# Spectral tower, last stage: fc1 in nine steps for four pairs of images, four pixel buffers, one fc2 bank

## The chip, the cores and the metric

The kernel runs on one core of a Trainium2 chip, in float32 throughout. The metric is the device time of one execution in microseconds. Three runs of the kernel before took 1894.09 to 1897.39 us, with a median of 1896.1 us. A profiled execution, taken apart from these, took 1897.62 us.

## The reference

The input has 64 images of 64 x 64 pixels with 3 channels. A first matmul lifts them to 32 channels. Four spectral layers follow: a 2-D FFT of which 20 x 20 modes are kept, a mixing of the channels mode by mode, the inverse FFT, plus a 1 x 1 convolution, then a Gelu. After that comes the head, which is what the change touches, and then a state-space scan with a gated projection and a feed-forward part with eight experts, each with a layer norm.

```python
# tok: 4 spectral layers, then the head
for sw, cw, cb in ((sw0, cw0, cb0), (sw1, cw1, cb1), (sw2, cw2, cb2), (sw3, cw3, cb3)):
    x1 = _spectral_conv(x, sw)                                 # keeps 20 x 20 modes
    x2 = jnp.einsum('bchw,oc->bohw', x, cw) + cb[None, :, None, None]
    x = _gelu(x1 + x2)
x = jnp.transpose(x, (0, 2, 3, 1))                             # 64 x 64 x 64 x 32
x = _gelu(x @ fc1_w + fc1_b)                                   # head, fc1: 32 -> 64
h = (x @ fc2_w + fc2_b)[..., 0]                                # head, fc2: 64 -> 1
# then
h = _layernorm(h + attn(h))                                    # conv, selective scan, gate
h = _layernorm(h + ffn(h))                                     # 64 -> 256 -> 8 experts
```

## The kernel before, in words

Images go in pairs (32 of them), and two pairs are one round q (QUADS = 16 rounds, p is 0 or 1). Each engine has its own program. They are kept in order by semaphores alone: an instruction waits until a counter has reached a value, and everything behind it on its engine waits too. A loop over rounds or pairs is written out once per engine.

The last spectral layer (`pe_front`, `act_front`, `dve_front`) leaves the pixels of each pair in device memory, `xt_dram`, as 128 x 2048 numbers. Partition 32a + c holds channel c of the pixels of group a. ScalarE issues these stores behind its Gelus (L471, L474). Then the head begins.

The head works on one pair at a time:

- The sync engine loads the pixels of a pair into one of two buffers, `xt_b[p]` (`load_head`, the DMA at L656). The load of a round waits until fc1 of the round before has read that buffer.
- TensorE computes fc1 in *fills*. A fill f = 4 dh + a, of 8 per pair, is two matmuls that contract the 32 channels of pixel group a. They go to the two 64-partition halves of one PSUM bank, with 512 columns each. `FILLS` packs them in three steps a pair: 3, 3 and 2 fills. The steps alternate between the four banks of ps_q (`Q_BANK`) and the four of ps_p (`P_BANK`), of which at most three are used (`pe_fc1`). Step n waits until the Gelu of step n - 2 has emptied its banks.
- ScalarE runs one Gelu for each step, with the bias of fc1, over all banks of the step at once (`act_fc1`, L718). It writes to `g_fc[p]`, of which there are two: one in px_buf for p = 0, and g_b for p = 1. The first Gelu of a pair waits (`reached(act, "pe_h", ...)`) until fc2 has read the pair before the last one, which lay in the same buffer.
- TensorE computes fc2 in two halves of 16 matmuls with 128 columns each (`pe_fc2`), over the 128 rows of the array in four column groups of 32. The result is 128 x 128 numbers in bank 3 of ps_q (p = 0) or of ps_p (p = 1): `FC2_BANK`. fc2 stands one pair behind fc1 in TensorE's program. The order within a pair is fc1 step 0, step 1, fc2 half 0 of the pair before, fc1 step 2, fc2 half 1 of the pair before (`pe_head_round`).
- VectorE adds the bias of fc2 and copies the result to `h_t` (`dve_head_out`, L726). fc2 of the pair that next uses the bank waits for this (`h_evac`).

In the profile a float32 matmul shows as two records, each with its own weight load. So a step of two fills shows as 8 records, a step of three as 12, and an fc2 half as 32. `mm` is a helper, so all matmuls of the layers and the head have the line L121. The tile names tell them apart: `ps_p` or `ps_q` `<-px_buf,fc` is fc1 when the shape is 32*64, and fc2 when it is 128*32. `px_buf` is the name of one large buffer that also holds `xt_b` and one half of `g_fc`. `z_buf` holds the convolution's input and the modes of the inverse transform during the layers, and scan data in the tail.

Of the kernel before, what the change touches and what calls it, by code (L numbers as in the profile page):

```python
# [8 lines left out]
ALU = mybir.AluOpType  # L9
# [21 lines left out]
def build_kernel(nc, t, out):  # L31
    with ExitStack() as ctx:
# [6 lines left out]
        def sem(name):  # L39
# [34 lines left out]
            "xt_store0", "xt_store1", "xt_load0", "xt_load1", "xb_load0", "xb_load1", "pe_cv",  # L74
            "pe_z", "z_dve", "z_act", "pe_f", "f_act", "pe_h", "h_evac",
# [47 lines left out]
        def first(i):  # L123
            return isinstance(i, int) and i == 0
# [516 lines left out]
        HEAD_LOADS = 3 * (QUADS + 1)  # L641

        FILLS = ((0, 3), (3, 3), (6, 2))
        FC1_BANKS, FC2_BANK = (Q_BANK, P_BANK), (Q_BANK[3], P_BANK[3])

        def fc1_step(q, p, n):
            return 6 * q + 3 * p + n

        def load_head(sp, q, p):

            if first(q):
                sp.wait_ge(s["pe_e"], pe_step(LAST - 1, QUADS, 3))
            else:
                sp.wait_ge(s["pe_f"], fc1_step(q - 1, p, 2) + 1)
            sp.wait_ge(s[f"xt_store{p}"], 16 * (QUADS * LAST + q + 1))
            sp.dma_start(xt_b[p], xt_dram[:, 2 * q + p, :]).then_inc(s[f"xb_load{p}"], 16)  # L656

        def pe_fc1(pe, q, p, n):

            reached(pe, "f_act", fc1_step(q, p, n) - 1)  # L660
            if n == 0:
                pe.wait_ge(s[f"xb_load{p}"], 16 * (HEAD_LOADS + q + 1))
            settle(pe)
            at, fills = FILLS[n]
            for f in range(at, at + fills):
                dh, a = f // 4, f % 4
                for x in range(2):
                    c = 512 * (2 * dh + x)
                    last = mm(pe, FC1_BANKS[(3 * p + n) % 2][f - at][64 * x:64 * x + 64, :],
                              fc1[32 * a:32 * a + 32, :], xt_b[p][32 * a:32 * a + 32, c:c + 512],  # L670
                              start=True, stop=True)
            last.then_inc(s["pe_f"], 1)

        def pe_fc2(pe, q, p, dh):

            pe.wait_ge(s["f_act"], fc1_step(q, p, 2) + 1)
            if dh == 0:
                reached(pe, "h_evac", 2 * q + p - 1)
            settle(pe)
            for u in range(4 * dh, 4 * dh + 4):  # L680
                for g in range(4):
                    last = mm(pe, FC2_BANK[p][32 * g:32 * g + 32, 0:128], fc2[:, 32 * u:32 * u + 32],
                              g_fc[p][:, 512 * u + 128 * g:512 * u + 128 * g + 128], start=(u == 0), stop=(u == 7))
            if dh:
                last.then_inc(s["pe_h"], 1)

        def pe_head_round(pe, q):

            for p in range(2):
                pe_fc1(pe, q, p, 0)  # L690
                pe_fc1(pe, q, p, 1)
                behind = (q, 0) if p else (None if first(q) else (q - 1, 1))
                if behind:
                    pe_fc2(pe, *behind, 0)
                pe_fc1(pe, q, p, 2)
                if behind:
                    pe_fc2(pe, *behind, 1)

        def pe_head(pe):

            pe.wait_ge(s["s3_dve"], TURNS * 4)
            pe.wait_ge(s["s3_act"], TURNS * 4)
            pe.wait_ge(s["x_ready"], X0 + 128 * 4)
            pe_head_round(pe, 0)
            with pe.Fori(1, QUADS) as q:
                pe_head_round(pe, q)
            for dh in range(2):
                pe_fc2(pe, QUADS - 1, 1, dh)

        def act_fc1(act, q):  # L710

            for p in range(2):
                for n, (at, fills) in enumerate(FILLS):
                    act.wait_ge(s["pe_f"], fc1_step(q, p, n) + 1)
                    if n == 0:
                        reached(act, "pe_h", 2 * q + p - 1)
                    src = (ps_q, ps_p)[(3 * p + n) % 2]
                    nc.scalar.activation(g_fc[p][:, 512 * at:512 * (at + fills)], src[:, 0:512 * fills], ACT.Gelu,  # L718
                                         bias=fc1_b[:, 0:1]).then_inc(s["f_act"], 1)

        def dve_head_out(dve, q, p):

            dve.wait_ge(s["pe_h"], 2 * q + p + 1)
            at = 128 * (2 * q + p)
            dst = h_t[:, at:at + 128] if isinstance(at, int) else h_t[:, bass.ds(at, 128)]
            nc.vector.tensor_scalar(dst, FC2_BANK[p][:, 0:128], h_bias[:, 0:1], None, ALU.add).then_inc(s["h_evac"], 1)  # L726
# [533 lines left out]
        def _(sp):  # L1260
# [33 lines left out]
            for p in range(2):  # L1294
                load_head(sp, 0, p)
            load_tail(sp)
            with sp.Fori(1, QUADS) as q:
                for p in range(2):
                    load_head(sp, q, p)
# [87 lines left out]
        def _(act):  # L1387
# [19 lines left out]
            with act.Fori(1, QUADS) as q:  # L1407
                act_fc1(act, q)
# [110 lines left out]
```

## Time and profile before

| what | value |
|---|---|
| median of three runs | 1896.1 us (1894.09 to 1897.39) |
| profiled execution, its own time | 1897.62 us |
| its span, first to last instruction | 1895.8 us |
| TensorE busy with matmuls | 1725.8 us, 91% |
| VectorE busy | 1061.6 us, 56% |
| ScalarE busy | 1054.3 us, 56% |
| mean granted clock of TensorE | 0.950 of 2.4 GHz |
| the head, 1421.4 to 1585.0 | 163.6 us: TensorE busy 162.97, ScalarE 128.94 |

The span is the time between the first and the last instruction of the profiled execution, and all places in the profile are given in microseconds from its start. The time outside it (1.8 us) is launch and end. The head takes 163.6 us, about a twelfth of the span. The granted clock is given as a share of full speed. It has two levels, 1.0 (2.4 GHz) and 0.5 (1.2 GHz), and a value between them is a mean over a stretch.

### The profile page before, as it was taken

The numbers are of one execution on the slowest core, as the hardware profiler recorded it, in microseconds if no ns is written. First come the engines' busy times: TensorE is split into PE (matmuls) and PEld (weight loads), VectorE is DVE, ScalarE is ACT, GpSimd is POOL, SyncE is SP. The second block draws the span as 40 slices with busy tenths as digits, with TensorE's granted clock in tenths as the row PEclk, the third lists the DMA queues.
The fourth block names the chain that finished last, engine by engine and source line by source line (L and its number), as shares of the span: only waits on it lengthen the run. The fifth ranks groups of instructions, "written<-read, shape, count | busy, mean of one in ns | idle before, by whom it ended". The sixth has DMA issues, their size and how long they took to land.

```text
span 1895.8 us, 151776 instructions
## 1 busy us (share of the span) xinstructions
PE 1725.8 (91%) x69154; PEld 1317.3 (69%) x69154; DVE 1061.6 (56%) x1697; ACT 1054.3 (56%) x1898; POOL 444.8 (23%) x641
## 2 busy tenths in 40 slices
PE   7799989997999889979998799799999998799695
PEld 5688878996888789978887799778874554222342
DVE  4466654554666545556665355556660004999658
ACT  3477764453777635446776344467777776333312
POOL 6233335001333250013332500133330000122000
PEclk9899998998999989989999799999998999899898
DMA  5355577662999966638999666379996651000001
GB/s 115 100 192 194 194 260 215 250 250 91 337 355 355 352 206 225 249 118 327 353 354 349 191 235 252 134 290 355 355 363 215 220 202 75 1 1 0 1 0 23
DMA packets 92574, 395.85 MB, mean 209 GB/s; under 512 B 29777, under 2 KB 46289, under 8 KB 46545
## 3 DMA queue, kind: packets, MB, share of 16 engines
q1 hardware_dynamic: 74064, 260.48, 39.7%
q10 hardware_dynamic: 18432, 134.23, 18.3%
q8 instruction: 63, 1.03, 0.2%
q14 instruction: 15, 0.11, 0.0%
HBM read 256.26 MB, written 138.41 MB: 208 GB/s over the span
## 4 chain that ended last, share of the span: by engine, by line
PE 79%; DVE 8%; issue 5%; POOL 3%; DMA 3%; ACT 1%; SPq 0%; DVEq 0%; ACTq 0%; POOLq 0%
PE ps_p L121 33%; PE ps_q L121 31%; PE ps_q L369 5%; PE ps_q L532 3%; PE ps_p L532 3%; DVE z_buf L1015 2%; DMA xt_scratch<-px_buf 2%; POOL px_buf L285 1%; PE ps_p L921 1%; POOL px_buf L1215 1%; DMA px_buf<-xt_scratch 1%; DVE px_buf L1010 1%; PE ps_p L883 1%; ACT px_buf L471 1%; DVE px_buf L1022 1%
## 5 line engine op out<-in xcount | busy, mean ns | idle before, releaser
L402 DVE COPY z_buf<-ps_q 128x512 f32<-128x512 f32 x384 | 242.4, 684 | 223.7 <-PE ps_q L121 223.6
L347 POOL COPY t_in<-modes 128x200 f32 (+1 forms) x264 | 134.2, 541 | 902.8 <-PE ps_q L369 510.2
L380 DVE COPY yt<-ps_q 64x320 f32<-64x320 f32 x528 | 255.0, 483 | 97.5 <-PE ps_q L369 92.0
L121 PE MATMUL ps_q<-tabs,yt 64*40 64x64 f32 x16384 | 272.8, 224 | 24.3 <-issue 9.0
L471 ACT ACTIVATE px_buf<-ps_p 128x512 f32<-128x512 f32 x512 | 264.5, 603 | 39.9 <-PE ps_p L121 36.4
L121 PE MATMUL ps_p<-tabs,z_buf 40*64 40x64 f32 x16384 | 272.2, 221 | 10.2 <-issue 10.2
L380 ACT COPY yt<-ps_q 64x320 f32<-64x320 f32 x528 | 222.6, 422 | 104.9 <-PE ps_q L369 100.3
L121 PEld LDWEIGHTS ps_q<-tabs,yt 64*40 64x40 f32 x16384 | 256.4, 119 | 31.9 <-issue 31.7
L121 PEld LDWEIGHTS ps_p<-tabs,z_buf 40*64 40x64 f32 x16384 | 253.8, 136 | 19.5 <-issue 10.8
L369 PEld LDWEIGHTS ps_q<-tabs,t_in 64*128 64x128 f32 x2640 | 96.2, 140 | 123.7 <-issue 123.7
L121 PE MATMUL ps_p<-tabs,px_buf 64*64 64x40 f32 x8064 | 141.8, 234 | 14.2 <-issue 14.2
L121 PEld LDWEIGHTS ps_p<-tabs,px_buf 64*64 64x64 f32 x8064 | 136.3, 144 | 15.9 <-issue 15.9
L402 ACT COPY z_buf<-ps_q 128x512 f32<-128x512 f32 x128 | 74.9, 585 | 125.2 <-PE ps_q L121 125.2
L121 PE MATMUL ps_q<-tabs,h_w 64*64 64x40 f32 x7680 | 125.5, 229 | 6.8 <-issue 6.8
L121 PEld LDWEIGHTS ps_q<-tabs,h_w 64*64 64x64 f32 x7680 | 119.5, 138 | 10.5 <-issue 7.1
L369 PE MATMUL ps_q<-tabs,t_in 64*128 64x64 f32 x2640 | 114.3, 230 | 12.6 <-POOL t_in L351 12.6
L1215 POOL TENSOR_TENSOR px_buf<-z_buf,modes 128x1024 f32<-128x1024 f32 x15 | 35.5, 2365 | 307.6 <-DVE z_buf L1015 271.4
L121 PE MATMUL ps_q<-px_buf,fc 128*32 128x128 f32 (+1 forms) x1536 | 94.8, 396 | 2.6 <-ACT px_buf L471 2.4
L121 PE MATMUL ps_q<-tabs,px_buf 64*64 64x40 f32 x4608 | 83.1, 235 | 14.1 <-issue 4.7
L351 POOL TENSOR_SCALAR t_in<-t_in 128x200 f32<-128x200 f32 x132 | 94.4, 715 | 0.1
L588 DVE COPY h_w<-ps_p 128x480 f32<-128x480 f32 x96 | 55.2, 575 | 68.8 <-PE ps_p L121 68.8
L121 PEld LDWEIGHTS ps_q<-tabs,px_buf 64*64 64x64 f32 x4608 | 78.5, 143 | 18.5 <-issue 18.4
(215 smaller groups left out, 2367.3 us busy)
## 6 DMA issues: line engine op xcount, KB each, us to landing
px_buf<-xt_scratch SPq DMA_DIRECT2D x182, 1024.0 KB, 6.0
xt_scratch<-px_buf ACTq DMA_DIRECT2D x128, 1024.0 KB, 5.2
z_buf<-xt_scratch SPq DMA_DIRECT2D x48, 1024.0 KB, 6.1
w_raw<-in_sw SPq DMA_DIRECT2D x16, 400.0 KB, 10.7
px_buf<-in_x SPq DMA_DIRECT2D x4, 768.0 KB, 8.1
xr_scratch<-z_buf SPq DMA_DIRECT2D x2, 768.0 KB, 7.8
xr_scratch<-g_b SPq DMA_DIRECT2D x2, 768.0 KB, 9.1
z_buf<-xr_scratch SPq DMA_DIRECT2D x64, 24.0 KB
```

What stands on the lines that cost most here:

```text
L121: return pe.matmul(*a, skip_group_check=True, **k)
L285: nc.gpsimd.tensor_copy(dst, src).then_inc(s["spread"], 1)
L347: nc.gpsimd.tensor_copy(turned[:, 0, :, :, r], src[:, :, :, r]).then_inc(s["t_in_ready"], 1)
L351: nc.gpsimd.tensor_scalar(turned[:, 1, :, :, 1], turned[:, 0, :, :, 0], -1.0, None, ALU.mult).then_inc(s["t_in_ready"], 1)
L369: last = pe.transpose(SLOT[v][r][:, 64 * k:64 * k + 64], t_in[rows, c:c + 128], ident[rows, rows])
L380: last = copy(dst[:, :, v].rearrange("p o (r x) -> p o r x", r=2), src[:, 16 * e:16 * e + 16, :, 0:KEPT // 2])
L402: return copy(z_px.rearrange("p (w o) -> p w o", o=CH)[:, :, c:c + 8], SLOT[half][e].rearrange("p (w o) -> p w o", o=8))
L471: nc.scalar.activation(xt_new[p][:, 512 * bank:512 * bank + 512], P_BANK[bank], ACT.Gelu).then_inc(s["x_ready"], 1)
L532: last = pe.transpose(dst, xt_b[p][rows, c:c + 128], ident[rows, rows])
L588: return copy(a_w[e].rearrange("p (m c) -> p m c", c=CH)[:, :, c0:c0 + cs], SLOT[n % 4][e][:, 0:40 * cs].rearrange("p (c m) -> p m c", m=40))
L1015: V.tensor_tensor_scan(scan_h[:, r], decay[:, r], scan_in[:, r], 0.0, ALU.mult, ALU.add).then_inc(s["scan_done"], 1)
L1215: nc.gpsimd.tensor_tensor(hc[:, r], scan_h[:, r], c_copy[n % 2], ALU.mult).then_inc(s["hc_pool"], 1)
```

## The change

Four pairs instead of two are one body of the loop (BODIES = 8 of them, index r; m is 0 to 3, the pair within the body). The 32 fills of a body are numbered through and packed in nine steps of 4, 3, 4, 3, 4, 3, 4, 3 and 4 fills. Steps with an even number use all four banks of ps_p, and steps with an odd number use three banks of ps_q. The ninth step and the first of the next body both use ps_p, and `pe_fc1` waits for all Gelus so far before step 0. Bank 3 of ps_q is the one fc2 bank for all pairs, so each fc2 waits for the copy of the pair just before it.

Steps 2, 4 and 6 contain fills of two pairs (7 | 8 to 10, 14 and 15 | 16 and 17, 21 to 23 | 24). Their Gelu is cut in two instructions at the pair's border, because `g_fc` still has two buffers in turn. The instruction that writes fill 8m first waits for fc2 of pair m - 2, as the first Gelu of a pair did before. `f_act` is counted once a step, behind its last instruction. `FILLED[m]` is the number of steps of the body after which pair m is complete (3, 5, 7, 9).

The pixels have four buffers, one for each m: `xt_b[0]`, `xt_b[1]` and the two halves of z_buf. The first loads into z_buf wait for the last inverse transform (`pe_px`), the others, as before, for the transforms of the third layer (`pe_e`). Later loads wait for the step that last read the buffer. On the sync engine the table for the tail is issued between the first two and the next two loads. VectorE's and GpSimd's programs stay as they were, but for the one bank.

```diff
--- before.py
+++ after.py
@@ -72,6 +72,7 @@
             "pe_c", "c_dve", "c_act", "spread_zero", "spread",
             "t_in_ready", "pe_s3", "s3_dve", "s3_act", "pe_e", "e_dve", "e_act", "pe_px", "pe_ph", "x_ready",
             "xt_store0", "xt_store1", "xt_load0", "xt_load1", "xb_load0", "xb_load1", "pe_cv",
+            "head_in0", "head_in1", "head_in2", "head_in3",
             "pe_z", "z_dve", "z_act", "pe_f", "f_act", "pe_h", "h_evac",
             "tail_in", "dve_step", "decay_zero", "pe_in", "conv_done", "uc_ready", "pe_delta",
             "v_ready", "e_ready", "sum_ready", "ln_ready", "a_ready", "delta_ready", "y_start",
@@ -638,92 +639,106 @@
 
 
 
-        HEAD_LOADS = 3 * (QUADS + 1)
-
-        FILLS = ((0, 3), (3, 3), (6, 2))
-        FC1_BANKS, FC2_BANK = (Q_BANK, P_BANK), (Q_BANK[3], P_BANK[3])
-
-        def fc1_step(q, p, n):
-            return 6 * q + 3 * p + n
-
-        def load_head(sp, q, p):
-
-            if first(q):
+        FILLS = ((0, 4), (4, 3), (7, 4), (11, 3), (14, 4), (18, 3), (21, 4), (25, 3), (28, 4))
+        STEPS, BODIES = len(FILLS), PAIRS // 4
+        FILLED = [max(n for n, (at, fills) in enumerate(FILLS) if at < 8 * m + 8) + 1 for m in range(4)]
+        FC1_BANKS, FC2_BANK = (P_BANK, Q_BANK), Q_BANK[3]
+        head_x = (xt_b[0], xt_b[1], z_buf[:, 0:2048], z_buf[:, 2048:4096])
+
+        def load_head(sp, r, m):
+
+            q, p = 2 * r + m // 2, m % 2
+            if not first(r):
+                sp.wait_ge(s["pe_f"], STEPS * (r - 1) + FILLED[m])
+            elif m < 2:
                 sp.wait_ge(s["pe_e"], pe_step(LAST - 1, QUADS, 3))
             else:
-                sp.wait_ge(s["pe_f"], fc1_step(q - 1, p, 2) + 1)
+                sp.wait_ge(s["pe_px"], 8 * PAIRS)
             sp.wait_ge(s[f"xt_store{p}"], 16 * (QUADS * LAST + q + 1))
-            sp.dma_start(xt_b[p], xt_dram[:, 2 * q + p, :]).then_inc(s[f"xb_load{p}"], 16)
-
-        def pe_fc1(pe, q, p, n):
-
-            reached(pe, "f_act", fc1_step(q, p, n) - 1)
-            if n == 0:
-                pe.wait_ge(s[f"xb_load{p}"], 16 * (HEAD_LOADS + q + 1))
-            settle(pe)
+            sp.dma_start(head_x[m], xt_dram[:, 4 * r + m, :]).then_inc(s[f"head_in{m}"], 16)
+
+        def pe_fc1(pe, r, n):
+
+            reached(pe, "f_act", STEPS * r + (n - 1 if n else 0))
             at, fills = FILLS[n]
             for f in range(at, at + fills):
-                dh, a = f // 4, f % 4
+                if f % 8 == 0:
+                    pe.wait_ge(s[f"head_in{f // 8}"], 16 * (r + 1))
+            settle(pe)
+            for f in range(at, at + fills):
+                m, dh, a = f // 8, f % 8 // 4, f % 4
                 for x in range(2):
                     c = 512 * (2 * dh + x)
-                    last = mm(pe, FC1_BANKS[(3 * p + n) % 2][f - at][64 * x:64 * x + 64, :],
-                              fc1[32 * a:32 * a + 32, :], xt_b[p][32 * a:32 * a + 32, c:c + 512],
-                              start=True, stop=True)
+                    last = mm(pe, FC1_BANKS[n % 2][f - at][64 * x:64 * x + 64, :], fc1[32 * a:32 * a + 32, :],
+                              head_x[m][32 * a:32 * a + 32, c:c + 512], start=True, stop=True)
             last.then_inc(s["pe_f"], 1)
 
-        def pe_fc2(pe, q, p, dh):
-
-            pe.wait_ge(s["f_act"], fc1_step(q, p, 2) + 1)
+        def pe_fc2(pe, r, m, dh):
+
+            p = m % 2
             if dh == 0:
-                reached(pe, "h_evac", 2 * q + p - 1)
-            settle(pe)
+                pe.wait_ge(s["f_act"], STEPS * r + FILLED[m])
+                reached(pe, "h_evac", 4 * r + m)
+                settle(pe)
             for u in range(4 * dh, 4 * dh + 4):
                 for g in range(4):
-                    last = mm(pe, FC2_BANK[p][32 * g:32 * g + 32, 0:128], fc2[:, 32 * u:32 * u + 32],
+                    last = mm(pe, FC2_BANK[32 * g:32 * g + 32, 0:128], fc2[:, 32 * u:32 * u + 32],
                               g_fc[p][:, 512 * u + 128 * g:512 * u + 128 * g + 128], start=(u == 0), stop=(u == 7))
             if dh:
                 last.then_inc(s["pe_h"], 1)
 
-        def pe_head_round(pe, q):
-
-            for p in range(2):
-                pe_fc1(pe, q, p, 0)
-                pe_fc1(pe, q, p, 1)
-                behind = (q, 0) if p else (None if first(q) else (q - 1, 1))
-                if behind:
-                    pe_fc2(pe, *behind, 0)
-                pe_fc1(pe, q, p, 2)
-                if behind:
-                    pe_fc2(pe, *behind, 1)
+        def pe_head_body(pe, r):
+
+            pe_fc1(pe, r, 0)
+            pe_fc1(pe, r, 1)
+            if not first(r):
+                pe_fc2(pe, r - 1, 3, 0)
+            pe_fc1(pe, r, 2)
+            if not first(r):
+                pe_fc2(pe, r - 1, 3, 1)
+            pe_fc1(pe, r, 3)
+            for m in range(2):
+                for dh in range(2):
+                    pe_fc1(pe, r, 4 + 2 * m + dh)
+                    pe_fc2(pe, r, m, dh)
+            pe_fc1(pe, r, 8)
+            pe_fc2(pe, r, 2, 0)
+            pe_fc2(pe, r, 2, 1)
 
         def pe_head(pe):
 
             pe.wait_ge(s["s3_dve"], TURNS * 4)
             pe.wait_ge(s["s3_act"], TURNS * 4)
             pe.wait_ge(s["x_ready"], X0 + 128 * 4)
-            pe_head_round(pe, 0)
-            with pe.Fori(1, QUADS) as q:
-                pe_head_round(pe, q)
+            pe_head_body(pe, 0)
+            with pe.Fori(1, BODIES) as r:
+                pe_head_body(pe, r)
             for dh in range(2):
-                pe_fc2(pe, QUADS - 1, 1, dh)
-
-        def act_fc1(act, q):
-
-            for p in range(2):
-                for n, (at, fills) in enumerate(FILLS):
-                    act.wait_ge(s["pe_f"], fc1_step(q, p, n) + 1)
-                    if n == 0:
-                        reached(act, "pe_h", 2 * q + p - 1)
-                    src = (ps_q, ps_p)[(3 * p + n) % 2]
-                    nc.scalar.activation(g_fc[p][:, 512 * at:512 * (at + fills)], src[:, 0:512 * fills], ACT.Gelu,
-                                         bias=fc1_b[:, 0:1]).then_inc(s["f_act"], 1)
+                pe_fc2(pe, BODIES - 1, 3, dh)
+
+        def act_fc1(act, r):
+
+            for n, (at, fills) in enumerate(FILLS):
+                act.wait_ge(s["pe_f"], STEPS * r + n + 1)
+                src = (ps_p, ps_q)[n % 2]
+                f = at
+                while f < at + fills:
+                    m, end = f // 8, min(at + fills, 8 * (f // 8) + 8)
+                    if f % 8 == 0:
+                        reached(act, "pe_h", 4 * r + m - 1)
+                    c = 512 * (f % 8)
+                    last = nc.scalar.activation(g_fc[m % 2][:, c:c + 512 * (end - f)],
+                                                src[:, 512 * (f - at):512 * (end - at)], ACT.Gelu,
+                                                bias=fc1_b[:, 0:1])
+                    f = end
+                last.then_inc(s["f_act"], 1)
 
         def dve_head_out(dve, q, p):
 
             dve.wait_ge(s["pe_h"], 2 * q + p + 1)
             at = 128 * (2 * q + p)
             dst = h_t[:, at:at + 128] if isinstance(at, int) else h_t[:, bass.ds(at, 128)]
-            nc.vector.tensor_scalar(dst, FC2_BANK[p][:, 0:128], h_bias[:, 0:1], None, ALU.add).then_inc(s["h_evac"], 1)
+            nc.vector.tensor_scalar(dst, FC2_BANK[:, 0:128], h_bias[:, 0:1], None, ALU.add).then_inc(s["h_evac"], 1)
 
         def view(buf, at, n=HALF):
             return buf[:, at:at + n]
@@ -1291,12 +1306,13 @@
                             load_back(sp, l, q, p, 2 * q + p)
                     for p in range(2):
                         load_back(sp, l, QUADS, p, None)
-            for p in range(2):
-                load_head(sp, 0, p)
-            load_tail(sp)
-            with sp.Fori(1, QUADS) as q:
-                for p in range(2):
-                    load_head(sp, q, p)
+            for m in range(4):
+                load_head(sp, 0, m)
+                if m == 1:
+                    load_tail(sp)
+            with sp.Fori(1, BODIES) as r:
+                for m in range(4):
+                    load_head(sp, r, m)
             load_bias_rows(sp)
             tail_store(sp)
 
@@ -1404,8 +1420,8 @@
             act_front(act, LAST)
             act.wait_ge(s["consts_in"], NCONST[0])
             act_fc1(act, 0)
-            with act.Fori(1, QUADS) as q:
-                act_fc1(act, q)
+            with act.Fori(1, BODIES) as r:
+                act_fc1(act, r)
             tail_act(act)
 
 
```

## Rows read from the trace of the kernel before

**Rows 1.** The page: busy time, share of the span and instructions of each engine.
```profile
PE 1725.8 (91%) x69154; PEld 1317.3 (69%) x69154; DVE 1061.6 (56%) x1697; ACT 1054.3 (56%) x1898; POOL 444.8 (23%) x641
```
**Rows 2.** Windows: length, busy us (instructions) by engine, PEclk, DMA share, GB/s.
```profile
1421.40:1585.00 163.60, 162.97 (x3072) 80.76 (x3072) 10.86 (x31) 128.94 (x97) 0.00 (x0) 0.97 0.57 207
1520.00:1560.00 40.00, 40.00 (x780) 20.08 (x780) 2.80 (x8) 32.21 (x25) 0.00 (x0) 1.00 0.60 214
1643.00:1787.00 144.00, 127.76 (x608) 38.74 (x605) 129.32 (x94) 49.65 (x49) 33.11 (x14) 0.96 0.00 1
1421.00:1430.00 9.00, 8.38 (x56) 2.13 (x56) 0.00 (x0) 5.45 (x5) 0.00 (x0) 0.51 0.67 262
```
**Rows 3.** Waits of the head, 1421 to 1586: total us, times, longest.
```profile
ACT px_buf L718 <- PE ps_q L121: 18.4, 17, 2.3
ACT g_b L718 <- PE ps_p L121: 15.3, 17, 0.9
PE ps_p L121 <- ACT g_b L718: 0.3, 1, 0.3
```
**Rows 4.** Timeline, weight loads of one pair (start us, duration, what), and one 28 pairs later.
```profile
1437.93 0.81 PEld L121 LDWEIGHTS ps_p<-g_b,fc 128*32 128x32 f32 x32 [0.81 <-issue]
1438.94 0.22 PEld L121 LDWEIGHTS ps_p<-px_buf,fc 32*64 32x64 f32 x12 [0.20 <-issue]
1440.82 0.81 PEld L121 LDWEIGHTS ps_q<-px_buf,fc 128*32 128x32 f32 x32 [0.81 <-issue]
1441.83 0.20 PEld L121 LDWEIGHTS ps_p<-px_buf,fc 32*64 32x64 f32 x8 [0.20 <-issue]
1442.85 0.81 PEld L121 LDWEIGHTS ps_q<-px_buf,fc 128*32 128x32 f32 x32 [0.81 <-issue]
1443.90 0.25 PEld L121 LDWEIGHTS ps_q<-px_buf,fc 32*64 32x64 f32 x12 [0.24 <-issue]
...
1577.69 0.22 PEld L121 LDWEIGHTS ps_p<-px_buf,fc 32*64 32x64 f32 x12 [0.20 <-issue]
```
**Rows 5.** Timeline: a convolution on four row groups, and a step of two fills.
```profile
1403.22 1.15 PE L121 MATMUL ps_p<-px_buf,conv_w 32*32 32x512 f32 x32
...
1441.83 1.09 PE L121 MATMUL ps_p<-px_buf,fc 32*64 32x512 f32 x8
```
**Rows 6.** Timeline: the Gelus of one pair and the first of the next.
```profile
1440.13 1.54 ACT L718 ACTIVATE g_b<-ps_p,fc_b 128x1536 f32<-128x1536 f32 x1 [0.93 <-PE ps_p L121]
1441.57 1.53 ACT L718 ACTIVATE g_b<-ps_q,fc_b 128x1536 f32<-128x1536 f32 x1
1442.99 1.11 ACT L718 ACTIVATE g_b<-ps_p,fc_b 128x1024 f32<-128x1024 f32 x1
1445.19 1.54 ACT L718 ACTIVATE px_buf<-ps_q,fc_b 128x1536 f32<-128x1536 f32 x1 [1.08 <-PE ps_q L121]
```
**Rows 7.** Groups by line, 1340 to 1896: the tail's Gelu over one bank.
```profile
L1182 ACT ACTIVATE px_buf<-ps_p,w_raw 128x512 f32<-128x512 f32 x16 | 11.0, 687 | 2.5 <-PE ps_p L883 2.3
```
**Rows 8.** Timeline: VectorE's copies behind the fc2 halves begun at 1437.93 and 1442.85.
```profile
1439.08 0.35 DVE L726 TENSOR_SCALAR h_t<-ps_p,h_bias 128x128 f32<-128x128 f32 x1 [4.63 <-PE ps_p L121]
...
1444.11 0.35 DVE L726 TENSOR_SCALAR h_t<-ps_q,h_bias 128x128 f32 x1 [4.68 <-PE ps_q L121]
```
**Rows 9.** Timeline: the end of the head.
```profile
1581.74 1.11 ACT L718 ACTIVATE g_b<-ps_p,fc_b 128x1024 f32<-128x1024 f32 x1
...
1582.97 1.72 PEld L121 LDWEIGHTS ps_p<-g_b,fc 128*32 128x32 f32 x64 [0.56 <-issue]
1583.00 1.95 PE L121 MATMUL ps_p<-g_b,fc 128*32 128x128 f32 x64 [0.32 <-ACT g_b L718]
```
**Rows 10.** Timeline: last inverse transform, first fc1 step, first two-fill step.
```profile
1418.82 0.24 PE L121 MATMUL ps_p<-tabs,z_buf 40*64 40x64 f32 x4
1421.49 1.15 PE L121 MATMUL ps_q<-px_buf,fc 32*64 32x512 f32 x6 [2.44 <-ACT px_buf L471]
...
1425.31 1.98 PE L121 MATMUL ps_q<-px_buf,fc 32*64 32x512 f32 x8
```
**Rows 11.** The line of the pixel loads, L656, 1430 to 1580.
```profile
DMA to landing us min/median/max: 4.7/4.8/5.6
```
**Rows 12.** Waits in the tail's scan, 1650 to 1780: total us, times, longest.
```profile
PEld ps_p L121 <- DVE px_buf L1022: 15.4, 13, 1.2
```

## The prediction

> **What bounds the kernel now.** I read the engine table, then the busy windows of the head (the stretch that the diff rewrites), then its waits, then its instructions in order of time. TensorE (PE) is busy 91% of the span [rows 1]. In the head it is busy all the time: 40.00 of 40 us in a stretch of steady state, at a granted clock of 1.00 (the 2.4 GHz level), while ScalarE (ACT) is busy 32.2 of 40 [rows 2]. The waits say the same from the other side: the Gelus sat idle 18.4 + 15.3 us for PE, while PE waited for a Gelu of the head once, 0.3 us, at its end [rows 3]. So PE bounds the head, and one pair of images costs what PE's program for it costs: from the first fc1 step of one pair (1438.94) to the same of the pair 28 later (1577.69) it is 138.75 us, 4.955 us a pair, 19.82 for four [rows 4].
>
> How the 4.96 is made up [rows 4]: steps 0 and 1 together 1.88 (1438.94 to 1440.82), an fc2 half 1.01, step 2 (two fills) 1.02, an fc2 half 1.05. A fill lies on one 32-row group of the array (group f % 4). Steps 0 and 1 are fills 0 to 5 and have to go twice through groups 0 and 1; step 2 goes once through groups 2 and 3. That is three passes a pair. A pass alone takes 1.02, two in a row 1.88, so 0.86 is the array's time and 0.16 the change from fc1 to fc2. I take 1.03 for an fc2 half.
>
> **What the change does to PE.** Four pairs have 32 fills in nine steps, and the groups of any step are distinct (step 2 has fills 7 to 10, groups 3, 0, 1, 2). So there are 9 passes for four pairs instead of 12. That four groups run side by side as two do is seen at the convolution: 32 records on all four row groups take 1.15 us, against 1.09 for the 8 records of a two-fill step [rows 5]. Weight loads come 0.22 us for 12 [rows 4], 0.018 each, two of them before a fill's first record; so 0.035 a fill, and a step of three alone costs 1.05, one of four 1.09 (bounds 1.02, as if the fills were free, and 1.15). PE's own work per body of four pairs: steps 0 and 1 together 1.91, steps 3 and 4 together 1.88, step 2, 6 and 8 at 1.09, steps 5 and 7 at 1.05, eight fc2 halves at 1.03: 17.4 us. Were PE still the bound, this would be a gain of 2.4 us a body.
>
> **What it does to ACT.** There were 12 Gelus for four pairs and there are 12: steps 2, 4 and 6 each cross from one pair to the next and are cut in two. Durations: 1.54 for 3 banks, 1.11 for 2 [rows 6], 0.69 for 1 bank (the hidden layer's Gelu with a bias [rows 7]); 0.424 a bank, so 1.96 for 4. Back to back one starts 0.10 before the last one's end (1440.13, 1441.57: 1.44 apart [rows 6]). Sum per body 32 banks x 0.424 + 12 x 0.16 = 15.5 us, as before. The Trainium skill warns of just this (TensorEngine Tiling (Array Packing), PSUM Bottleneck): speeding TensorE up by tiles does not speed up the evacuation, which may become the bottleneck. The rows disagree as far as it concerns throughput: 15.5 is still below 17.4.
>
> **The wait that takes over.** Neither sum decides. g_fc has two halves, so the Gelu that writes the first fill of pair m has to wait for fc2 of pair m - 2. Before, fc2 of pair i - 2 stood in PE's program ahead of pair i's step 0, and the wait was always met. Now the steps run ahead of pair borders, and fc2 stands behind. Fill 16 (pair 2) is in step 4, but fc2 of pair 0 stands behind steps 4 and 5. Queued behind the waiting Gelu are all later Gelus; and PE's step n waits for Gelu n - 2. I follow the chain through one body with these hand-overs: fc1 step's start to its Gelu 1.19 to 1.29 for three fills (1438.94 to 1440.13, 1443.90 to 1445.19 [rows 4, 6]), 1.25 taken; second fc2 half's start to the engine that waits for it 1.15 to 1.26 (1437.93 to 1439.08, 1442.85 to 1444.11 [rows 4, 8]), 1.20 taken; Gelu's end to PE 0.12 (1582.85 to 1582.97 [rows 9]).
> - Step 4 to step 6: PE does step 4 (1.09), fc2 half (1.03), step 5 (1.05) and starts the second half of fc2 of pair 0 at 3.17. Released at +1.20 = 4.37, the Gelu of fills 16 and 17 takes 1.11, +0.12: step 6 starts at 5.60. (ACT had been ready for it at 1.25 + 1.11 = 2.36 less overlap; PE idles from 4.20 to 5.60.)
> - Step 6 to step 8: the same with one bank left: 3.17 + 1.20 + 0.69 + 0.12 = 5.18.
> - Step 8 to step 0 of the next body: nine is odd, both use the P banks, so step 0 waits for the Gelu just before it: 1.25 + 1.96 + 0.12 = 3.33. PE's two fc2 halves of pair 2 cover it but for 0.18.
> - Step 0 to step 2: the Gelu of step 0: 1.25 + 1.96 + 0.12 = 3.33 (PE's work 2.94).
> - Step 2 to step 4: fills 8 to 10 wait for fc2 of the last body's pair 3, whose second half stands behind step 2: 1.09 + 1.20 + 1.54 + 0.12 = 3.95.
>
> Sum 21.39 us a body, against 19.82: +1.57, times 8 bodies +12.6 us. PE idles some 4 us in each body.
>
> **The rest.** The head begins at the low clock: 0.51 granted from 1421 to 1430 [rows 2], after PE had stood still 2.44 us [rows 10], and a two-fill step then takes 1.98 [rows 10]. This remains; but body 0 has no fc2 of a body before it, and PE partly waits anyway, so the loss is smaller: -0.6. Pixel loads: four buffers for two. A load lands 4.7 to 5.6 us after its issue [rows 11]; it had 5.6 (1438.30, at the end of step 2, to 1443.90), and PE never waited for it, so more room is worth 0. The two new buffers lie in z_buf and can be filled only when the last inverse transform is done (about 1419 [rows 10]); pixels 2 are wanted in step 4, some 9 us after 1421.5: landed by 1425 to 1429, cost 0, at most 2 once. fc2 has one bank: between pair m's last half and pair m + 1's first there is always an fc1 step, 1.05 or more, and the DVE's copy of 0.35 begins 0.1 to 0.2 after fc2's end [rows 8]: covered; without the cover 0.5 a pair. SP's queue: the tail's table is issued between head loads, as early as before. Total +12.
>
> The profiled execution took 1897.6 us outside a span of 1895.8, 1.5 above the median 1896.1 of the runs shown. 1897.6 + 12 = 1909.6; by the median 1908.
>
> **Bounds.** Four-fill steps at 1.02 or 1.15 move five places a body, -0.35 to +0.3; the hand-overs at their ends (1.19 or 1.29, 1.15 or 1.26) -0.3 to +0.3; the Gelu's end to PE, one row, twice as long +0.6 at worst, none -0.6. Not all together: +-0.6 a body, 1903 to 1913.
>
> **Rivals.**
> 1. *PE stays the bound.* For it: PE is full now, and three of twelve passes go. Then a body takes 17.4 and the time is 1896 - 8 x 2.4 = 1877. Without the reuse wait, but with the bank waits, the same chains give about 18.5 a body, 1885. It decides at the release of fills 16, 24 and 8: fc2 of the pair two back would have to be done when ACT comes to them, 2.26 us after step 4's start and not 4.37, and step 6 to 8 likewise. Against it: the order of PE's program, and each duration in it is seen. Chance 0.10.
> 2. *The waits are mostly covered* and the body comes to about 19.8: each handover at its short end and the reuse chain shorter by 1.5 us. 1896; chance 0.05.
> 3. *The clock falls in the gaps.* PE gets idle pieces of 1.4 and 1.0 us that it doesn't have now. The head's start shows the price of one episode of some 8 us: half of it, 4 us of PE's work, is lost at most, and the whole head (1421.49 to 1583.00 + 1.95 [rows 9, 10]) is 4.9 longer than 32 x 4.955, with its filling and draining in that; I take 3. Against it: in the tail's scan PE is busy 127.8 of 144 us, with waits of up to 1.2 us [rows 12], and the granted clock is 0.96 [rows 2]. One such episode in each body: 1908 + 8 x 3 = 1932. Chance 0.07. The Trainium skill speaks for this rival (TensorE: Matmul & The Clock Gate, A second HAM failure mode: psum-queue depth-cycling): micro-idles while cycling through PSUM banks can make the clock swing between its levels. By that rule the head's clock would come to lie well below 1.00; the scan's rows don't show it.
>
> **How the numbers follow.** The forecast has 0.78, 1908 us, own range 1903 to 1913. The range takes in most of rivals 2 and the beginning of 3: 1897 to 1918, leaving out rival 1 and full episodes. Slower by over 0.2% (3.8 us, what a measurement of this kernel can tell from no change): 0.85. Within: 0.05. Faster: 0.10.
>
> **What would show it.** PE's busy share in the head falls from 100% to about 81%; ACT's work stays near 129 us [rows 2], in a head of about 175 us. The Gelu of 128x1024 that reads ps_p in the second part of step 4 starts about 2 us after the one before it ends, and its releaser is PE's fc2; the next four-fill step starts 0.12 after its end. Body period 21.4. Wrong it is if the period is under 20, if PE has no gap before steps 6 and 8, or if the clock in the head is under 0.9.

## The result, and the profile after

| | median | runs | head in the profiled execution |
|---|---|---|---|
| before | 1896.3 us | 5, 1894.1 to 1897.4 | 163.5 us |
| changed | 1907.2 us | 5, 1906.0 to 1913.8 | 176.8 us |

The ratio is 1.0067, with a 95% interval of 1.004 to 1.0095. The change makes the kernel slower by 0.4 to 0.95%, 10.9 us by the medians. The forecast was 1908 us. The profiled execution of the changed kernel is one of the two long ones (1912.6 us), so the heads of the two profiled executions are compared here, and not their spans. The head is counted from its first fc1 matmul to the end of its last fc2: 1421.49 to 1583.00 + 1.95 before [rows 9, 10], and 1420.96 to 1595.82 + 1.95 after. That is 13.3 us more.

The first line of the page of the changed kernel, then the windows of the whole head, of its start, and of two bodies in steady state (length, busy us and instructions of PE, PEld, DVE, ACT, POOL, then granted clock, DMA share, GB/s), answer to [rows 1, 2]:

```profile
PE 1705.8 (89%) x69154; PEld 1308.3 (68%) x69154; DVE 1062.1 (56%) x1697; ACT 1056.6 (55%) x1898; POOL 445.7 (23%) x641
```
```profile
1420.90:1597.80 176.90, 146.07 (x3072) 75.99 (x3072) 10.88 (x31) 129.74 (x97) 0.00 (x0) 0.96 0.52 192
...
1420.00:1430.00 10.00, 7.57 (x64) 2.04 (x72) 0.00 (x0) 6.80 (x7) 0.00 (x0) 0.50 1.01 426
...
1480.00:1523.00 43.00, 35.46 (x776) 18.93 (x770) 2.81 (x8) 32.20 (x25) 0.00 (x0) 1.00 0.54 195
```

PE is no longer full: 35.46 of 43 us, at a clock that is still 1.00. ACT's work in the head is the same (129.7 against 128.9 us). No engine has more to do, and the head is longer all the same, so the time must be in waits. The waits of the head (engine and line, whom they waited for, total, times, longest) answer to [rows 3]:

```profile
ACT px_buf L730 <- PE ps_q L122: 16.0, 8, 2.7
PE ps_p L122 <- ACT g_b L730: 15.2, 22, 0.9
ACT px_buf L730 <- PE ps_p L122: 15.1, 9, 2.4
PE ps_p L122 <- ACT px_buf L730: 14.1, 16, 1.3
ACT g_b L730 <- PE ps_q L122: 13.9, 15, 1.5
...
PE ps_p L122 <- DMA z_buf<-xt_scratch: 0.9, 1, 0.9
PE ps_q L122 <- DVE h_t L741: 0.6, 1, 0.6
```

Before, ACT waited for PE, and PE for ACT only once, 0.3 us at the end. Now each waits for the other. The entries to read closely are the first and the fifth: Gelus that wait for PE's *ps_q*, 8 times and 15 times. The Gelus that show up there read ps_p, as the next rows show. A Gelu that reads ps_p and waits for a matmul into ps_q waits for fc2, whose bank is the fourth of ps_q. The counts fit too: fill 16 goes to px_buf once in each of 8 bodies, and fills 8 and 24 go to g_b, 7 and 8 times, since the first body has no pair before it for fill 8 to wait for. The stretch of one body in order of time, PE's weight loads first (a step of four fills has 16, or four rows that add up to 16 where two pixel buffers mix; an fc2 half has 32):

```profile
1484.82 0.27 PEld L122 LDWEIGHTS ps_p<-z_buf,fc 32*64 32x64 f32 x16 [1.14 <-issue]
...
1488.24 0.44 PEld L122 LDWEIGHTS ps_p<-px_buf,fc 32*64 32x64 f32 x16 [0.66 <-issue]
...
1491.79 0.27 PEld L122 LDWEIGHTS ps_p<-px_buf,fc 32*64 32x64 f32 x16 [0.65 <-issue]
...
1495.67 0.19 PEld L122 LDWEIGHTS ps_p<-px_buf,fc 32*64 32x64 f32 x5 [1.57 <-issue]
...
1496.75 0.81 PEld L122 LDWEIGHTS ps_q<-px_buf,fc 128*32 128x32 f32 x32 [0.81 <-issue]
1497.76 0.22 PEld L122 LDWEIGHTS ps_q<-z_buf,fc 32*64 32x64 f32 x12 [0.20 <-issue]
1498.79 0.81 PEld L122 LDWEIGHTS ps_q<-px_buf,fc 128*32 128x32 f32 x32 [0.81 <-issue]
1501.17 0.27 PEld L122 LDWEIGHTS ps_p<-z_buf,fc 32*64 32x64 f32 x16 [1.56 <-issue]
...
1504.29 0.81 PEld L122 LDWEIGHTS ps_q<-g_b,fc 128*32 128x32 f32 x32 [0.81 <-issue]
1506.24 0.27 PEld L122 LDWEIGHTS ps_p<-z_buf,fc 32*64 32x64 f32 x16 [1.14 <-issue]
```

And ACT's Gelus of the same body, which answer to [rows 6]:

```profile
1489.71 1.97 ACT L730 ACTIVATE px_buf<-ps_p,fc_b 128x2048 f32<-128x2048 f32 x1 [1.68 <-PE ps_p L122]
...
1494.02 1.54 ACT L730 ACTIVATE g_b<-ps_p,fc_b 128x1536 f32<-128x1536 f32 x1 [0.30 <-PE ps_q L122]
...
1496.91 1.11 ACT L730 ACTIVATE g_b<-ps_p,fc_b 128x1024 f32<-128x1024 f32 x1
1499.94 1.11 ACT L730 ACTIVATE px_buf<-ps_p,fc_b 128x1024 f32<-128x1024 f32 x1 [1.91 <-PE ps_q L122]
1500.95 1.53 ACT L730 ACTIVATE px_buf<-ps_q,fc_b 128x1536 f32<-128x1536 f32 x1
...
1505.44 0.69 ACT L730 ACTIVATE g_b<-ps_p,fc_b 128x512 f32<-128x512 f32 x1 [1.48 <-PE ps_q L122]
```

Step 4 begins at 1495.67. The Gelu of its first two fills runs from 1496.91. The Gelu of its other two stands still for 1.91 us and starts at 1499.94, 1.15 after the second fc2 half of pair 0 (1498.79). It ends at 1501.05, and step 6 begins at 1501.17. The whole chain lies open in five rows. Fill 24 does the same at 1504.29, 1505.44 and 1506.24.

### The profile page after: what moved, and what is told of

It is laid out like the page before. It is cut to its first block, busy times and chain, and to the rows that moved or that the text cites. A ratio compares the mean times of both kernels' runs of the same rounds, so it can differ in the third digit from the quotient of the medians.

```text
span 1910.8 us, 151593 instructions
## 1 busy us (share of the span) xinstructions
PE 1705.8 (89%) x69154; PEld 1308.3 (68%) x69154; DVE 1062.1 (56%) x1697; ACT 1056.6 (55%) x1898; POOL 445.7 (23%) x641
## 3 DMA queue, kind: packets, MB, share of 16 engines
q8 instruction: 66, 1.08, 0.2%
## 4 chain that ended last, share of the span: by engine, by line
PE 75%; DVE 8%; issue 6%; ACT 4%; POOL 3%; DMA 2%; SPq 0%; ACTq 0%; DVEq 0%; POOLq 0%
PE ps_p L122 31%; PE ps_q L122 30%; PE ps_q L370 5%; PE ps_q L533 3%; PE ps_p L533 3%; ACT g_b L730 2%; DVE z_buf L1030 2%; DMA xt_scratch<-px_buf 2%; POOL px_buf L286 1%; PE ps_p L936 1%; ACT px_buf L730 1%; POOL px_buf L1230 1%; DVE px_buf L1025 1%; PE ps_p L898 1%; ACT px_buf L472 1%
## 5 line engine op out<-in xcount | busy, mean ns | idle before, releaser
L122 PE MATMUL ps_q<-tabs,yt 64*40 64x64 f32 x16384 | 270.2, 223 | 25.5 <-issue 10.9
L741 DVE TENSOR_SCALAR h_t<-ps_q,h_bias 128x128 f32 (+1 forms) x32 | 11.2, 351 | 169.0 <-PE ps_q L122 169.0
L589 ACT COPY h_w<-ps_p 128x480 f32<-128x480 f32 x96 | 47.4, 494 | 78.1 <-PE ps_p L122 78.1
```

Source lines behind the costliest of these rows:

```text
L122: return pe.matmul(*a, skip_group_check=True, **k)
L589: return copy(a_w[e].rearrange("p (m c) -> p m c", c=CH)[:, :, c0:c0 + cs], SLOT[n % 4][e][:, 0:40 * cs].rearrange("p (c m) -> p m c", m=40))
```

## The experiments

The reason to test is that the two g_fc buffers, read late by fc2, hold ScalarE up. The rivals are the bank hand-over at the body's end, the cut Gelus, the one fc2 bank, the pixel loads and the clock. Ratios below are against the kernel before, run on the same chip as the experiment. There its medians were 1899.4 us for the first four, and 1899.9 for the last three. The changed kernel was not run again there, so comparisons with it go by the head and by the body in the profiles, one profiled execution each.

**Four g_fc buffers.** The wait is taken away by giving it nothing to wait for:

```diff
-        g_fc = (w_blk[:, 8192:12288], g_b[:, :])
+        g_fc = (w_blk[:, 8192:12288], g_b[:, :], modes[:, 0:4096], modes[:, 4096:8192])
...
-                        reached(act, "pe_h", 4 * r + m - 1)
+                        reached(act, "pe_h", 4 * r + m - 3)
```

One line more, not shown, holds ScalarE's first Gelu until GpSimd's last reads of modes are done; the profile shows no wait there.

> The changed kernel with four g_fc buffers for two (the two new ones in modes, which is free in the head), so that the Gelu of pair m waits for fc2 of pair m - 4. Theory (the reuse wait costs the time): a body falls from 21.4 us to about 18.6 (step 4 to 6 from 5.5 to about 4.2, step 6 to 8 from 5.1 to 4.2, step 2 to 4 from 3.9 to 3.5), in all 8 x 2.8 = 22 us less than the changed kernel, about 1886, and 10 faster than the kernel before. Rival (the bank hand-over from step 8 to step 0 and the cut Gelus cost it): the body stays at 21.4 or falls by under 0.5. Rival (PE bound): 17.4 a body, 1875.

Measured: 1884.9 us, ratio 0.9921 (0.9903 to 0.9939). The head is 154.9 us, 21.9 less than the changed kernel's; 22 were expected. Its steps of four fills in one body, and the two Gelus around the border of pairs 1 and 2:

```profile
1477.65 0.19 PEld L122 LDWEIGHTS ps_p<-px_buf,fc 32*64 32x64 f32 x5 [1.17 <-issue]
...
1481.78 0.23 PEld L122 LDWEIGHTS ps_p<-z_buf,fc 32*64 32x64 f32 x16 [0.20 <-issue]
...
1485.88 0.23 PEld L122 LDWEIGHTS ps_p<-z_buf,fc 32*64 32x64 f32 x16 [0.20 <-issue]
...
1489.28 0.40 PEld L122 LDWEIGHTS ps_p<-px_buf,fc 32*64 32x64 f32 x16 [0.67 <-issue]
```
```profile
1478.89 1.11 ACT L729 ACTIVATE g_b<-ps_p,fc_b 128x1024 f32<-128x1024 f32 x1
1479.91 1.11 ACT L729 ACTIVATE modes<-ps_p,fc_b 128x1024 f32<-128x1024 f32 x1
```

The second Gelu now follows the first after 1.02 us, with no idle time. Step 4 to 6 is 4.13 us (5.50 in the changed kernel), step 6 to 8 is 4.10 (5.07). The reuse wait is shown to be the cause: all else of the change stands, and the kernel is faster than before. The pure PE bound of 17.4 us a body isn't reached: the body is 18.65 on average over six. PE still waits for a Gelu before three steps of each body, here steps 0, 2 and 4, 1.16 us in all:

```profile
1489.31 1.25 PE L122 MATMUL ps_p<-px_buf,fc 32*64 32x512 f32 x16 [0.43 <-ACT modes L729]
...
1492.83 1.12 PE L122 MATMUL ps_p<-px_buf,fc 32*64 32x512 f32 x16 [0.41 <-ACT px_buf L729]
...
1496.30 0.66 PE L122 MATMUL ps_p<-px_buf,fc 32*64 32x512 f32 x4 [0.32 <-ACT g_b L729]
```

The median fell further below the kernel before (14.5 us) than the head did (8.6). The head of this profiled execution, which is the fastest of its five, also began at 1411, not at 1421: there the layers ahead of it took 10 us less. Why they did, and what the other four executions did, is not shown.

**The fc2 halves together.** The same wait, moved and not removed:

```diff
-                for dh in range(2):
-                    pe_fc1(pe, r, 4 + 2 * m + dh)
-                    pe_fc2(pe, r, m, dh)
+                pe_fc1(pe, r, 4 + 2 * m)
+                pe_fc2(pe, r, m, 0)
+                pe_fc2(pe, r, m, 1)
+                pe_fc1(pe, r, 5 + 2 * m)
```

> The changed kernel with PE's order alone altered: both fc2 halves of pair 0 stand behind step 4 and ahead of step 5, those of pair 1 behind step 6 and ahead of step 7. Same instructions and waits. Theory (the Gelu of fills 16 and 24 waits for the second half of fc2): each is released 1.05 us earlier, so step 4 to 6 falls from 5.5 to about 4.5 and step 6 to 8 from 5.1 to about 4.2, a body from 21.4 to about 19.5 to 19.9: 12 to 15 us less than the changed kernel, 1892 to 1896, even with the kernel before. Rivals (hand-over of banks, cut Gelus, low clock): no change from the changed kernel, or slower, because step 5 comes a microsecond later.

Measured: 1895.8 us, ratio 0.997 (0.9954 to 0.9986); the head 158.8 us. The body is 19.51 on average over six (1443.75 to 1560.82). In ACT's rows the two idle times before the Gelus of fills 16 and 24 shrink, from 1.91 to 0.74 and from 1.48 to 0.31, each by 1.17:

```profile
1493.16 1.11 ACT L731 ACTIVATE px_buf<-ps_p,fc_b 128x1024 f32<-128x1024 f32 x1 [0.74 <-PE ps_q L122]
...
1497.49 0.69 ACT L731 ACTIVATE g_b<-ps_p,fc_b 128x512 f32<-128x512 f32 x1 [0.31 <-PE ps_q L122]
```

Step 8 to 0 grows by 0.4 us in exchange, since step 7 and its Gelu come later. An order that costs no buffer gives back all that the change lost, and 0.3 us a body more (19.51 against 19.82 before). The head gained 4.7 us on the kernel before, but not all of that is the order's: its low clock at the start lasted about 3.4 us, against 10.2 before. The two experiments together name the place: it is the second fc2 half behind steps 5 and 7.

**One fc2 bank, alone in the kernel before.**

```diff
-        FC1_BANKS, FC2_BANK = (Q_BANK, P_BANK), (Q_BANK[3], P_BANK[3])
+        FC1_BANKS, FC2_BANK = (Q_BANK, P_BANK), (Q_BANK[3], Q_BANK[3])
...
-                reached(pe, "h_evac", 2 * q + p - 1)
+                reached(pe, "h_evac", 2 * q + p)
```

> The kernel before with bank 3 of ps_q for fc2 of every pair, each waiting for VectorE's copy of the pair just before: one part of the change alone. Theory: covered by fc1 steps 0 and 1 (1.88 us against 0.5 to 0.6), 0 us, but for 0.3 once at the end of the head, where fc2 of pair 31 follows fc2 of pair 30: 1896.5. Rival (the one bank costs): 32 x 0.5 = 16 us more.

Measured: 1897.9 us, ratio 0.999 (0.9969 to 1.001), the head 163.5 us as before. The one wait it adds, in the list of waits of its head:

```profile
PE ps_q L121 <- DVE h_t L726: 0.6, 1, 0.6
```

It comes once in 32 pairs, at the end of the head, where the kernel before had waited 0.3 for the last Gelu [rows 9]. The cover here is two fc1 steps, longer than the one step that the changed kernel has ahead of fc2 of pairs 1 and 2; but that kernel's own list above shows the same single wait of 0.6.

**Four g_fc buffers, two Gelus not cut.** With pairs 0, 1 and 2 side by side in modes, the Gelus of steps 2 and 4 need no cut:

```diff
-        g_fc = (w_blk[:, 8192:12288], g_b[:, :], modes[:, 0:4096], modes[:, 4096:8192])
+        g_fc = (modes[:, 0:4096], modes[:, 4096:8192], modes[:, 8192:12288], g_b[:, :])
...
-                    m, end = f // 8, min(at + fills, 8 * (f // 8) + 8)
-                    if f % 8 == 0:
+                    m, end = f // 8, min(at + fills, 24 if f < 24 else 32)
+                    m = (end - 1) // 8
+                    if m > (f - 1) // 8:
```

> The changed kernel with four g_fc buffers of which the first three lie in a row in modes, so that the Gelus of step 2 (fills 7 to 10) and step 4 (14 to 17) are one instruction each; only step 6 is still cut. Beside the run with four buffers and all three cuts it gives the price of a cut. Theory: 0.16 us of ScalarE a cut, on the path in part: body 18.3 to 18.6, 0 to 3 us less than that run, about 1884. Rival (cuts are what costs in the change): over 8 us less than that run.

Measured: 1889.3 us, ratio 0.9935 (0.9919 to 0.9951). The body is 18.57 against 18.65, so a cut costs 0.04 us where it stands on the path, a quarter of the 0.16 that it costs ScalarE. The head is 152.1, 2.8 less; 0.6 of that is the bodies, the rest its first body, where the low clock lasted about 7 us against almost 14. The medians of the two stand the other way round (1884.9 and 1889.3), but their intervals overlap and do not rank them. Cuts are not what the change costs.

**Two pixel buffers.** The other way round, to see what the four buffers do:

```diff
-        head_x = (xt_b[0], xt_b[1], z_buf[:, 0:2048], z_buf[:, 2048:4096])
+        head_x = (xt_b[0], xt_b[1], xt_b[0], xt_b[1])
...
+            if m >= 2:
+                sp.wait_ge(s["pe_f"], STEPS * r + FILLED[m - 2])
+            elif not first(r):
+                sp.wait_ge(s["pe_f"], STEPS * (r - 1) + FILLED[m + 2])
```

> The changed kernel with the two pixel buffers of before (pair 2 loads into the buffer of pair 0 when step 2 has read it, pair 3 into that of pair 1 after step 4, and so on). Theory: a load lands 4.8 us after its issue, and its issue is about 1.2 us after step 2's start, so step 2 to 4 grows from 3.9 to about 6.0 and step 4 to 6 from 5.5 to about 6.0; a body 21.4 + 2.6 = 24.0, 8 x 2.6 = 21 us more than the changed kernel, about 1928. Rival (loads were never close, as in the kernel before): no change.

Measured: 1946.7 us, ratio 1.0251 (1.0222 to 1.028), the head 207.1 us. The direction was right and the expected size too small: 30.3 us more in the head than the changed kernel has, where 21 were expected. Step 2 to 4 is near what was expected, 6.30 us (1476.51 to 1482.81) against 6.0. What I had not priced stands behind it, in PE's timeline and in the windows of the same place, the longest of the bodies:

```profile
1478.60 1.10 PE L122 MATMUL ps_q<-px_buf,fc 32*64 32x512 f32 x12
1482.84 2.01 PE L122 MATMUL ps_p<-px_buf,fc 32*64 32x512 f32 x16 [3.14 <-DMA px_buf<-xt_scratch]
...
1491.21 1.12 PE L122 MATMUL ps_p<-px_buf,fc 32*64 32x512 f32 x16 [1.33 <-ACT px_buf L730]
```
```profile
1482.80:1489.90 7.10, 7.04 (x92) 3.07 (x92) 0.00 (x0) 1.11 (x1) 0.00 (x0) 0.56 0.38 148
1489.90:1496.00 6.10, 4.17 (x92) 2.11 (x92) 0.70 (x2) 4.57 (x4) 0.00 (x0) 1.00 0.34 121
```

PE stood still for 3.14 us, waiting for the load. Then it ran 7 us at a granted clock of 0.56, mostly the 1.2 GHz level: the step of four fills took 2.01 and not 1.12. Step 4 to 6 grew to 8.37 us (1482.81 to 1491.18), against the 6.0 expected; a body takes 25.7 on average over five. Two bodies later almost the same stop left the clock alone:

```profile
1534.97 1.12 PE L122 MATMUL ps_p<-px_buf,fc 32*64 32x512 f32 x16 [3.05 <-DMA px_buf<-xt_scratch]
```
```profile
1525.20:1549.60 24.40, 17.64 (x384) 9.41 (x384) 1.35 (x5) 16.20 (x12) 0.00 (x0) 1.00 0.47 170
```

That body took 24.4 us, near the 24.0 expected, and its step 4 to 6 took 6.21. So the waits alone cost 3.0 us a body, 24 in eight bodies by this one, and the low clock about 6 more (an estimate: 30.3 less 24). The third rival of the prediction is real, but not with the gaps of this change: 1.33 and 0.90 us of standing still left the clock at 1.00 in all its steady bodies.

**Pixels of pairs 2 and 3 in g_b.** All four first loads can be issued ahead of the head (the fourth g_fc buffer moves to px_buf, not shown):

```diff
-        head_x = (xt_b[0], xt_b[1], z_buf[:, 0:2048], z_buf[:, 2048:4096])
+        head_x = (xt_b[0], xt_b[1], g_b[:, 0:2048], g_b[:, 2048:4096])
...
-            elif m < 2:
+            else:
                 sp.wait_ge(s["pe_e"], pe_step(LAST - 1, QUADS, 3))
-            else:
-                sp.wait_ge(s["pe_px"], 8 * PAIRS)
```

> The version with four g_fc buffers and the Gelus of steps 2 and 4 in one instruction, with the pixels of pairs 2 and 3 in g_b instead of z_buf (so that all four first loads can be issued before the head; the fourth g_fc buffer lies in px_buf). Theory: the body stays at 18.7; the wait of 0.9 us for the pixels in the first body goes, and with it some low clock: 1 to 2 us less than the version with z_buf, the head about 151 us, in all about 1887. Rival: nothing at the start hangs on the pixels, 0.

Measured: 1887.6 us, ratio 0.9937 (0.9917 to 0.9957), the body 18.57. A miss for the theory: about 151 us were expected for the head, and it is 154.1, 2.0 longer than with z_buf. There was no wait to take away: in the version with two Gelus not cut, which has z_buf and the same Gelus, PE waits for no pixels at all; the 0.9 us is a row of the changed kernel. The first two stretches of the head show where the 2.0 come from:

```profile
1416.40:1423.00 6.60, 5.99 (x50) 1.84 (x56) 0.00 (x0) 3.57 (x3) 0.00 (x0) 0.50 1.01 426
1423.00:1430.00 7.00, 6.49 (x76) 2.17 (x68) 0.00 (x0) 5.20 (x3) 0.00 (x0) 0.57 0.95 380
```

The clock stayed low for longer than in the version with z_buf, where the first 7 us are at 0.55 and the next 7 at 0.96. The first body took 22.0 us here and 19.8 there, which is more than the whole difference. With one profile each it is open whether the edit or the single execution made the low clock last. By the medians the two versions are the same.

**The order on top of four buffers.** For pair 0 both fc2 halves stand ahead of step 5, for pair 1 the order is the old one, and the rest is as in the run before this:

```diff
-                for dh in range(2):
-                    pe_fc1(pe, r, 4 + 2 * m + dh)
-                    pe_fc2(pe, r, m, dh)
+                pe_fc1(pe, r, 4 + 2 * m)
+                pe_fc2(pe, r, m, 0)
+                if m:
+                    pe_fc1(pe, r, 7)
+                pe_fc2(pe, r, m, 1)
+                if not m:
+                    pe_fc1(pe, r, 5)
```

> As the run with the pixels in g_b, and in addition both fc2 halves of pair 0 stand ahead of step 5 (pair 1 as before). With four g_fc buffers no Gelu waits for fc2, so by the theory the order is worth almost nothing now: body 18.5 to 18.7, 0 to 1.5 us less. Rival (the order of the fc2 halves is itself what gave the gain with two buffers): again some 10 us less.

Measured: 1889.0 us, ratio 0.9937 (0.9916 to 0.9957); the body is 18.28 over five, 0.29 less and below the 18.5 to 18.7 expected, the head 153.8. Ahead of these five PE once stood still for 1.27 us in the middle of fc2, at 1462.3, with no releaser in the profile; that is in the head and not in the bodies. With two buffers the order of both pairs gave 1.9 a body, with four that of one pair gives 0.3. The order mattered mostly for the wait; where the 0.3 come from is open.

## Why the prediction was right, point by point

The chain through one body, in us, each column read from a single body of its profile. The last two columns are the runs with four buffers and with the halves together:

| from step to step | forecast | changed | four g_fc | halves together |
|---|---|---|---|---|
| 4 to 6 | 5.60 | 5.50 | 4.13 | 4.33 |
| 6 to 8 | 5.18 | 5.07 | 4.10 | 3.90 |
| 8 to 0 | 3.33 | 3.42 | 3.40 | 3.86 |
| 0 to 2 | 3.33 | 3.55 | 3.51 | 3.65 |
| 2 to 4 | 3.95 | 3.88 | 3.48 | 3.89 |
| body | 21.39 | 21.42 | 18.62 | 19.63 |

- *PE bounds the head before; a pass costs 0.86, the change to fc2 0.16.* Right. A step of four fills before an fc2 half takes 1.08 (1495.67 to 1496.75), 1.09 was taken.
- *The wait of fills 16 and 24.* Right in place, price and releaser. Each is 0.1 cheaper than forecast: 0.05 is the hand-over (1.15, and 1.20 taken), the rest PE's steps ahead of it (1495.67 to 1498.79 is 3.12, and 3.17 taken).
- *Step 0 to step 2.* Too low by 0.22: the Gelu of step 0 starts 1.47 us after it (1488.24 to 1489.71), not 1.25. Steps 0 and 1 together took 2.09 (1488.24 to 1490.33), and 1.91 was taken. Step 0's weight loads stretch over 0.44 us there instead of 0.27; in the body that begins at 1445.44 they don't, and step 0 to 2 took 3.41. What makes them stretch is not shown. That the misses of the five stretches cancel to 0.03 in the sum is luck.
- *Fill 8 and the bank hand-over.* Right to 0.1. With four buffers three places keep the body at 18.6 and off 17.4: step 8 to 0 is 3.40, on 3.15 of PE's work, step 0 to 2 is 3.51, on 2.94, and step 2 to 4 is 3.48, on about 3.0 (an estimate: 2.09 to step 3, and a pass of 0.9). The third is no hand-over of banks but ScalarE itself: from the Gelu of step 0 on its Gelus run back to back until step 4 is released.
- *ACT's throughput.* Not the bound of the body; 129.7 us in a head of 176.8.
- *The first body.* Taken at -0.6, wrong in sign. The first four pairs took 22.4 us before (1421.49 to 1443.90) and 24.5 after (1420.96 to 1445.44): +2.1, where a steady body has +1.6. In it lie the 0.9 us for pixels 2 (bounded at 2, taken at 0) and a low clock that lasted longer, about 13.7 us against 10.2: at 1431.78 an fc2 half still took 1.83. The pixels came late because their load, issued at 1418.53, took about 11 us (step 4 starts at 1429.84) and not the 4.7 to 5.6 of [rows 11], in a stretch where the DMA engines were full (share 1.01).
- *fc2's one bank is always covered.* Right in the loop, wrong once at the end, 0.6.
- *The total.* 12 were forecast for the head, 13.3 came in the profiled execution, and the medians differ by 10.9. The gap of 2.4 us between these two is within the spread of 8 us that five runs of the changed kernel have, and no trace shows where it lies. So the wait that was forecast is right in kind and in size, 21.44 us a body on average over six for 21.39, but that the median came within 1 us of 1908 is partly luck.

The rival with PE as the bound would have given 1877. Its condition was that no Gelu waits for fc2. The version with four g_fc buffers meets it, and its body came to 18.6, near the 18.5 that the prediction gave for that case, and not to 17.4. Its median of 1884.9 stands beside a kernel before of 1899.4, so it is 14.5 less, where 1885 beside 1896 would have been 11.

## What to carry to other kernels

A step packing that saves passes on the bound engine lets producers run ahead of the borders of the data; then look at the buffer of the *consumer* behind them, and at where in the bound engine's program the instruction stands that frees it. Draw the loop release, producer, consumer, release once around the body: where it is longer than any engine's work, its length is the period. When the ring (the set of buffers used in turn) is short, first move the instruction that frees it forward (here 1.9 us a body, without a buffer), then add buffers (here 2.8 in place of the 1.9).

## What the runs showed of the hardware

- TensorE ran on at the full clock with stops of 1.33 and 0.90 us in each body of 21.4 us. In the version with two pixel buffers the step behind a stop of 3.14 us for a load, and what followed it for 7 us, ran at 0.56. After a stop of 3.05 us in the same execution the clock stayed at 1.00. The length of the stop alone does not tell which of the two comes.
- The same holds at the start of the head. PE stood still for 2.1 to 2.8 us there in all nine profiles. In eight the clock fell to its low level (0.50) within 1 us of the end of that stop, for about 3.4 us in the shortest case (halves together) and 13.7 in the longest (the changed kernel among them); in the version with two pixel buffers (a stop of 2.09 us) it stayed at 1.00.
- The profiles of the versions differ ahead of what was edited: the head began at 1411 and 1416 us in two of them and at 1421 to 1423 in the others. The kernel before spread over 1891 to 1906 us in 20 runs. For effects of a few microseconds a stretch of the profile tells more than the median; the cause of the spread stays open.
